# x, y and the intermediate x1 moved in fewer, larger transfers in a four-stage image pipeline

## The edit

- x1 of images 1 and later is stored to a DRAM tensor (`x1_dram`) by convolution group, 7 transfers an image, and is read back as rows by one transfer (`load_x1`). The copy in x2 is read from the same tensor, in place of SBUF, and follows the load of x1. Image 0 keeps the old way.
- Windows of x are loaded, from image 2 on, by 8 transfers of 16 partitions (one for each window row, over 20 windows) and one for either edge window; they wait for all groups at once. y of images 0 to 6 is stored by 6 such transfers and one for the last window.
- The order on SyncE, the waits and the counts of semaphores follow.

```diff
-        n_y = NBLK
+        n_y = OUT_ROWS + 1
+        n_x1st = NG + 1
+        n_xd = WIN + 2
...
+        def by_row(t, b, first, n):
+
+            one = t[bass.ds(b, 1), :, first:first + 1, :]
+            return bass.AP(tensor=one.tensor, offset=one.offset, ap=[[H * W, C], [OUT_ROWS * W, n], [1, W]])
+
+        def load_x_rows(sp, b):
+
+            sp.wait_ge(cA.s_dl, NG if is_int(b, 2) else at(NG, b))
+            for r in range(WIN):
+                sp.dma_start(cA.win[C * r:C * (r + 1), 1:NBLK - 1, :],
+                             by_row(x, b, window_row(1) + r, NBLK - 2)).then_inc(cA.s_win, 16)
+            for k in (0, NBLK - 1):
+                h0 = window_row(k)
+                lo, hi = max(h0, 0), min(h0 + WIN, H)
+                sp.dma_start(cA.win[(lo - h0) * C:(hi - h0) * C, k, :],
+                             x[bass.ds(b, 1), :, lo:hi, :].rearrange("b c h w -> (b h) c w")).then_inc(cA.s_win, 16)
...
+        def store_x1(sp, b, g):
+
+            sp.wait_ge(cA.s_out, at(NG, b, g + 1))
+            k0, kn = SPLIT_G[g]
+            k2 = min(k0 + kn, NBLK - 1)
+            out = (cA1 if is_int(b, 1) else cA).out
+            one = x1_dram[bass.ds(b, 1), OUT_ROWS * k0:OUT_ROWS * k2, :, :]
+            sp.dma_start(bass.AP(tensor=one.tensor, offset=one.offset,
+                                 ap=[[W, OP], [OP * W, k2 - k0], [1, W]]), out[:, k0:k2, :])\
+                .then_inc(s_x1st, 16)
+            if g == NG - 1:
+                first = FULL - (LAST_ROW + 1)
+                sp.dma_start(x1_dram[bass.ds(b, 1), FULL:H, :, :].rearrange("b h c w -> (b h c) w"),
+                             out[first * C:OP, NBLK - 1, :]).then_inc(s_x1st, 16)
+
+        def load_x1(sp, b):
+
+
+
+            if is_int(b, 1):
+                sp.wait_ge(s_keep, 16)
+                sp.wait_ge(s_DN, NCHK)
+            sp.wait_ge(s_x1st, at(16 * n_x1st, b))
+            sp.dma_start(x1[:, :, :], x1_dram[bass.ds(b, 1), :, :, :].rearrange("b h c w -> (b h) c w"))\
+                .then_inc(s_x1, 16)
...
         def keep_x1(sp, b):
 
 
@@ -296,9 +342,11 @@
             if is_int(b, 0):
                 sp.wait_ge(s_x1, x1_moved(1))
                 sp.wait_ge(s_x1_pool, 16 * n_x1_pool)
+                sp.dma_start(x2[:, :, :], x1[:, :, :]).then_inc(s_keep, 16)
             else:
                 sp.wait_ge(sC_bn, at(2, b, -1))
-            sp.dma_start(x2[:, :, :], x1[:, :, :]).then_inc(s_keep, 16)
+                sp.dma_start(x2[:, :, :], x1_dram[bass.ds(b, 1), :, :, :].rearrange("b h c w -> (b h) c w"))\
+                    .then_inc(s_keep, 16)
 
...
+        def y_rows(b, lo, hi):
+            return y[bass.ds(b, 1), :, lo:hi, :].rearrange("b c h w -> (b h) c w")
+
+        def store_y_last_row(sp, b):
+
+            sp.dma_start(y_rows(b, H - 1, H), cC.out[OP - C:OP, NBLK - 1, :]).then_inc(s_yrow, 16)
+
+        def store_y_rows(sp, b):
+
+            sp.wait_ge(cD.s_out, at(NG, b, NG))
+            sp.wait_ge(s_ycol, at(1, b, 1))
+            for r in range(OUT_ROWS):
+                sp.dma_start(by_row(y, b, r, NBLK - 1), cD.out[C * r:C * (r + 1), 0:NBLK - 1, :]).then_inc(s_y, 16)
+            first = FULL - (LAST_ROW + 1)
+            sp.dma_start(y_rows(b, FULL, H - 1), cD.out[first * C:OP - C, NBLK - 1, :]).then_inc(s_y, 16)
+
...
             if has_C:
                 for g in range(NG):
                     load_x2(sp, i - 1, g)
-            keep_x1(sp, i)
+            if is_int(i, 0):
+                keep_x1(sp, i)
             if nxt:
-                sp.wait_ge(s_keep, at(16, i, 16))
-                sp.wait_ge(s_DN, at(NCHK, i, NCHK))
-                for g in range(NG):
-                    rows_from_windows(sp, i + 1, g)
+                load_x1(sp, i + 1)
+            if not is_int(i, 0):
+                keep_x1(sp, i)
             if has_D:
-                store_y(sp, i - 2)
+                store_y_rows(sp, i - 2)
             store_x2(sp, i, 0)
             store_x2(sp, i, 1)
             if has_C:
                 windows_from_windows(sp, i - 1)
+                store_y_last_row(sp, i - 1)
+            if has_A:
+                store_x1(sp, i + 2, 0)
+                store_x1(sp, i + 2, 1)
+                store_x1(sp, i + 2, 2)
             if load:
-                for g in range(NG):
-                    load_x(sp, i + 3, g)
+                load_x_rows(sp, i + 3)
+            if has_A:
+                store_x1(sp, i + 2, 3)
+                store_x1(sp, i + 2, 4)
             store_x2(sp, i, 2)
+            if has_A:
+                store_x1(sp, i + 2, NG - 1)
             store_x2(sp, i, 3)
             store_x2_edges(sp, i)
...
                 elif c is cA and part == 0:
-                    dve.wait_ge(cA.s_win, at(16 * NBLK, b, -16 * NBLK))
+                    dve.wait_ge(cA.s_win, at(16 * n_xd, b, -16 * n_xd))
...
             if g == 0:
-                if c is cA and not is_int(b, 0):
-                    act.wait_ge(s_x1, x1_moved(b))
-                    if is_int(b, 2):
-                        act.wait_ge(s_x1_pool, 16 * n_x1_pool)
+                if c is cA and is_int(b, 2):
+                    act.wait_ge(s_x1, x1_moved(1))
+                    act.wait_ge(s_x1_pool, 16 * n_x1_pool)
+                elif c is cA and not is_int(b, 0) and not is_int(b, 1):
+                    act.wait_ge(s_x1st, at(16 * n_x1st, b, -16 * n_x1st))
                 if c is cC and is_int(b, 0):
-                    act.wait_ge(s_x1, x1_moved(2))
+                    act.wait_ge(s_x1st, 16 * n_x1st)
                 if c is cC:
                     wait(act, cD.s_win, at(16 * n_x3, b))
                     wait(act, s_ycol, at(1, b))
@@ -1243,15 +1313,18 @@
...
                 rows_from_windows(sp, 0, g)
-            for g in range(NG):
-                load_x(sp, 2, g)
+            load_x_rows(sp, 2)
+            for g in range(NG):
+                store_x1(sp, 1, g)
             cycles(sp, sp_cycle)
             for g in range(NG):
                 load_x2(sp, B - 1, g)
-            store_y(sp, B - 2)
+            store_y_rows(sp, B - 2)
             windows_from_windows_last(sp)
-            store_y(sp, B - 1, SP_Y)
-            sp.wait_ge(s_y, 16 * (n_y * B - windows_of(POOL_Y)))
+            store_y_last_row(sp, B - 1)
+            store_y(sp, B - 1, SP_Y, s_y_sp)
+            sp.wait_ge(s_y_sp, 16 * windows_of(SP_Y))
+            sp.wait_ge(s_y, 16 * n_y * (B - 1))
             sp.wait_ge(s_yrow, 16 * B)
 
```

More of the change, by code:

```diff
@@ L93, in build @@
 def build(nc, x, w0, b0, w2, w3, consts, y, rows_dram):
+    x1_dram = nc.dram_tensor("x1_dram", (B, H, C, W), mybir.dt.float32, kind="Internal").ap()
     f32, f32r = mybir.dt.float32, mybir.dt.float32r
@@ L209, in build @@
         s_x1 = sem("x1_rows_loaded")
+        s_x1st = sem("x1_stored")
         s_x1_pool = sem("x1_rows_0_loaded_by_pool")
@@ L232, in build @@
         s_yrow = sem("y_last_row_stored")
+        s_y_sp = sem("last_y_stored_by_sp")
         s_y_pool = sem("y_stored_by_pool")
@@ L255, in x1_moved @@
         def x1_moved(b):
-            return at(16 * n_x1, b, -16 * n_x1_pool)
+            return at(16, b, 16 * (n_x1 - n_x1_pool - 1))
+        def by_row(t, b, first, n):
[11 more added lines that the diff above has]
+                             x[bass.ds(b, 1), :, lo:hi, :].rearrange("b c h w -> (b h) c w")).then_inc(cA.s_win, 16)
         def load_x(eng, b, g):
@@ L267, in load_x @@
                 eng.wait_ge(s_zero, 2)
-            else:
-                done = cA.s_win
-                eng.wait_ge(cA.s_dl, NG if is_int(b, 2) else at(NG, b - 1, g + 1))
             k0, kn = SPLIT_G[g]
@@ L282, in rows_from_windows @@
             k0, kn = SPLIT_G[g]
-            out = (cA1 if is_int(b, 1) else cA).out
+            out = cA.out
             for k in range(k0, k0 + kn):
@@ L366, in windows_from_windows_last, with store_y @@
                 .then_inc(s_tail[-1], 16)
-        def store_y(sp, b, groups=range(NG), done=None):
-            done = done or s_y
+        def y_rows(b, lo, hi):
[9 more added lines that the diff above has]
+            sp.dma_start(y_rows(b, FULL, H - 1), cD.out[first * C:OP - C, NBLK - 1, :]).then_inc(s_y, 16)
+        def store_y(sp, b, groups, done):
             def rows(lo, hi):
-                return y[bass.ds(b, 1), :, lo:hi, :].rearrange("b c h w -> (b h) c w")
+                return y_rows(b, lo, hi)
             wait(sp, s_ycol, at(1, b, 1))
-            if 0 in groups:
-                sp.dma_start(rows(H - 1, H), cC.out[OP - C:OP, NBLK - 1, :]).then_inc(s_yrow, 16)
             for g in groups:
```

## What the kernel has to compute

```python
x = x + conv3x3(gn(x), w0) + b0         # A, zero padding
x = x + newton_schulz(gn(x), 5)         # B, each 128x128 channel as a matrix
x = x + conv3x3_circular(gn(x), w2)     # C, by FFT in the reference
x = x + mask(conv3x3(gn(x), w3))        # D, zero padding, last row and column are 0
# newton_schulz(W, n): X = W.T / (norm1(W) * norminf(W)); n times: X = X @ (2I - W @ X)
```

## Baseline

| | |
|---|---|
| time, median of 3 runs | 797.71 us (796.5 to 798.39) |
| time of the profiled execution | 802.89 us |
| its span | 801.1 us |
| TensorE (PE) busy | 625.7 us (78%) |
| VectorE (DVE) busy | 534.0 us (67%) |
| ScalarE (ACT) busy | 384.4 us (48%) |
| GpSimd (POOL) busy | 198.3 us (25%) |
| mean granted TensorE clock | 0.904 |
| hardware DMA queue | 87054 packets, 66.73 MB, 29.0% of 16 engines |
| chain that ended last, by engine | PE 40%, DVE 25%, SyncE's issuing (SPq) 17%, DMA 8% |

### Its profile

The page is one execution under the profiler, slowest core; times in us unless marked ns, Lnnn a source line. Parts: engine busy times, 40 slices in busy tenths (PEclk is TensorE's granted clock), DMA queues, the critical chain, the costliest instruction groups (busy, mean ns, idle before and its releaser), DMA issues.

```text
span 801.1 us, 11705 instructions
## 1 busy us (share of the span) xinstructions
PE 625.7 (78%) x3752; PEld 523.5 (65%) x3752; DVE 534.0 (67%) x1304; ACT 384.4 (48%) x559; POOL 198.3 (25%) x289
## 2 busy tenths in 40 slices
PE   0776689449995889949897689949997697997766
PEld 0555678348774778748775677748776576887544
DVE  3765685567874778756784778746884569647561
ACT  0333255315655357624666256734666243754542
POOL 5132123022321225211241224312241213210312
PEclk9997799869998899969999799979999698999888
DMA  5233013401442232411452132521332231513431
GB/s 147 50 104 96 17 40 98 137 16 49 113 160 58 74 82 90 149 53 53 112 168 65 48 100 74 167 60 57 73 112 90 69 82 36 161 39 72 129 96 52
DMA packets 88632, 69.11 MB, mean 86 GB/s; under 512 B 6974, under 2 KB 81630, under 8 KB 86654
## 3 DMA queue, kind: packets, MB, share of 16 engines
q1 hardware_dynamic: 87054, 66.73, 29.0%
q0 software_dynamic: 1536, 1.86, 0.9%
HBM read 23.46 MB, written 16.91 MB: 50 GB/s over the span
## 4 chain that ended last, share of the span: by engine, by line
PE 40%; DVE 25%; SPq 17%; DMA 8%; issue 5%; ACT 5%; POOL 0%; DVEq 0%; ACTq 0%
PE conv_ps L681 21%; SPq L286 13%; DMA x<-x 5%; DVE zl L935 5%; PE z L770 4%; PE z L761 3%; PE z L763 3%; PE z L765 3%; SPq L275 3%; DVE stB L607 2%; DVE bn_D L469 2%; PE z L756 2%; DMA x<-out_A 2%; ACT d_A L581 2%; PE spare_ps L781 1%
## 5 line engine op out<-in xcount | busy, mean ns | idle before, releaser
L935 DVE SCALAR_TENSOR_TENSOR zl<-z,zh 128x1024 fp32r<-128x1024 f32 x128 | 154.4, 1219 | 66.9 <-ACT zh L868 64.3
L761 PE MATMUL z<-zh 128*128 128x256 f32 x512 | 160.0, 312 | 14.5 <-DVE zl L935 14.5
L868 ACT ACTIVATE zh<-z 128x1024 fp32r<-128x1024 f32 x128 | 130.4, 1020 | 71.1 <-PE z L765 37.7
L763 PE MATMUL z<-zl,zh 128*128 128x256 f32 x512 | 151.9, 297 | 0.0
L765 PE MATMUL z<-zh,zl 128*128 128x256 f32 x512 | 151.5, 296 | 0.0
L761 PEld LDWEIGHTS z<-zh 128*128 128x128 f32 x512 | 106.0, 207 | 23.9 <-DVE zl L935 20.7
L681 PE MATMUL conv_ps<-d_A,w_D 128*96 128x512 f32 (+1 forms) x432 | 105.5, 394 | 16.9 <-DVE w_D L539 16.0
L681 PE MATMUL conv_ps<-d_C,w_C 128*96 128x512 f32 (+1 forms) x486 | 114.2, 382 | 0.7 <-issue 0.6
L681 PE MATMUL conv_ps<-d_A,w_A 128*96 128x512 f32 (+1 forms) x378 | 98.1, 410 | 14.8 <-DVE w_A L539 10.8
L763 PEld LDWEIGHTS z<-zl,zh 128*128 128x128 f32 x512 | 105.8, 207 | 1.1
L765 PEld LDWEIGHTS z<-zh,zl 128*128 128x128 f32 x512 | 105.3, 206 | 0.0
(11 more groups left out here) (182 smaller groups left out, 940.3 us busy)
## 6 DMA issues: line engine op xcount, KB each, us to landing
win_C<-rows_dram SPq DMA_DIRECT2D x40, 256.0 KB, 4.0
win_A<-x SPq DMA_DIRECT2D x132, 64.0 KB
x<-x SPq DMA_DIRECT2D x8, 1024.0 KB, 5.5
rows_dram<-x SPq DMA_DIRECT2D x32, 256.0 KB
y<-out_D SPq DMA_DIRECT2D x160, 48.0 KB
win_D<-out_C SPq DMA_DIRECT2D x7, 1056.0 KB, 6.8
x<-out_A SPq DMA_DIRECT2D x139, 48.0 KB
win_D<-out_C SPq DMA_DIRECT2D x14, 160.0 KB, 5.9
```

The source lines that it names most:

```text
L761: pe.matmul(z[s][:, m, :], zh[s][:, m, 0:128], zh[s][:, m, :], start=False, stop=True, skip_group_check=True)
L763: pe.matmul(z[s][:, m, :], zh[s][:, m, 0:128], zl[s][:, m, :], start=False, stop=True, skip_group_check=True)
L868: act.activation(zh[s][:, :, :], z[s][:, :, :], ACT.Copy, scale=ROOT[j]).then_inc(s_zh[s], 1)
L935: dve.scalar_tensor_tensor(zl[s][:, :, :], z[s][:, :, :], ROOT[j], zh[s][:, :, :].bitcast(f32), ALU.mult, ALU.subtract).then_inc(s_zl[s], 1)
```

## Expected

VectorE's wait for x1 rows, issued by SyncE after a copy, was taken to bound the kernel. 797.7 - 65.7 = 732.0 us, clock gain and exposed waits offsetting, plus 1 us: 733 us, range 720 to 750 us.

## Measured

The edit saved 8.3% of the run time.

The changed kernel takes 731.72 us (median of 4 runs, 727.03 to 740.99) against 797.89 us: a ratio of 0.9167, with a 95% interval of 0.9104 to 0.9229. It is clearly faster. One of the four executions, the 740.99 us, was in a slower state and is not in the ratio. The profiled execution took 734.72 us, with a span of 732.6 us and a mean granted TensorE clock of 0.952 (0.904 before).

The account below looks back on a forecast made before the run.

Parts of the forecast that it names:

- its two parts: Before the x1 rows: the 5.08 us copy of x1 into x2, then row transfers issued one per window, 422.7 to 439.5 us.
- the sum: Whole run: 797.7 - 65.7 = 732.0 us, clock gain and newly exposed waits set off, plus 1 us for the first cycle.
- That the wait goes whole: VectorE's wait for x1 rows before the next image's row statistics: all 65.7 us in 7 waits would vanish.
- 1 us for the first cycle: First cycle: 1 us added because load, copy and stores still come one after the other there.
- the early arrival: x1 rows there at about 423 us, at worst near 428 us; VectorE asks at about 434 us.
- the 11 us: Steady-cycle lead of the x1 rows, at about 423 us, over VectorE's demand at about 434 us.
- The 8.6 us: VectorE's wait for x1 rows in a steady cycle, about 8.6 us, used to place its demand at about 434 us.
- That the saved issues of x lie off the path: SyncE: saved issues of x and y are its own time, off the path once the x1 wait is gone.
- That the clock's gain is eaten by other waits: After the long wait: TensorE clock gains about 10 us in all; waits between TensorE, ScalarE and VectorE take as much.
- The way to the other side: 16-partition transfers make x windows or y's store late, beyond 8.6 us a cycle; 12 us late gives about 820 us.
- The prediction's rival: Slow 16-partition transfers of x or y make things late, about 820 us; chance of slower by over 0.2%: 0.03.
- That both parts of the x1 path matter: Head of the x1 chain: one 1 MB load from DRAM, and the 5.08 us copy into x2 no longer before it.

## Afterwards

### Why the prediction came out right, and which steps of it failed

The main cause of the gain is the route of x1. In the kernel before, VectorE stood 65.7 us in 7 waits for rows of x1 that SyncE could issue only after a copy of x1, one window at a time. With x1 alone sent through DRAM and loaded in one transfer, x and y left as they were, the kernel took 740.74 us against 796.88 us, a ratio of 0.9276; with x and y alone changed it took 834.07 us. The prediction named this wait, its size and its two parts, and put the time at 733 us; measured are 731.72 us. That the figure is so close is in part luck: 15.1 us of the wait stayed that were to go, and 18.2 us of VectorE's other idle time went, for which the sum had nothing net.

- **That the wait goes whole: 50.6 of the 65.7 us went.** The prediction had the rows in place some 11 us before VectorE asks for them in every cycle, and put down 1 us for the first cycle. Three things came out otherwise. The wait for image 0's rows is part of the 65.7 us, and the change leaves these rows on the old way: 2.4 us before, 3.6 us after. The first wait after that one, now behind the new load, fell only from 14.1 to 7.8 us; there VectorE asks 17.5 us after the last part of x2 is ready, in later cycles 22 us after it. The five later waits, 9.5 to 10.1 us each before, fell to 3.7 us together, but nothing is left of the early arrival: in one cycle of the changed kernel the load starts at 471.76 us, lands at 479.12 us, and VectorE had asked 1.1 us earlier.
- **Where the 11 us went: the load moved, the demand did not.** The 8.6 us that the prediction took for a steady wait is an average with image 0 in it; a steady one was 10.1 us, so VectorE asked at 431.8 us and not at 434 us. That is 22.1 us after x2 was ready (409.6 us), and in the changed kernel it is 21.9 us (456.2 and 478.1 us). But what used to start 7.7 us after x2 was ready (the copy, at 417.3 us) is now the load, and it starts 15.6 us after it. SyncE itself is late with the x2 store that comes before the windows of C (ready at 456.2 us, stored at 462.0 us): it waited until 450.5 us for the last group of conv A, and then issued the windows of x and the stores of x1 to DRAM. The store lands in 5.28 us and not 2.1 us, behind the windows of x. And the load takes 7.4 us where the copy took 5.1 us, beside the windows of C and the copy; one that ran alone took 4.79 us.
- **That the saved issues of x lie off the path: wrong for x, right for y.** With x put back to 22 transfers, and all else changed, the kernel took 741.62 us, 10 us more, and the intervals do not overlap (0.9254 to 0.9373 against 0.9104 to 0.9229). With y alone in strided transfers the kernel before took 797.84 us against 796.7 us. Once the long wait was gone, SyncE's queue stood on the chain at the end of a cycle. With x and y in their old transfers the x2 store waited 11 us in that queue, against 5.9 us in the changed kernel. But the gain in the queue is largely lost again as the store lands later (5.28 us against 2.06 us). In the kernel with only x put back, the time from x2 ready to the windows of C is longer by 3.2 us over the run, and VectorE's wait for x1 is no longer (14.8 us against 15.1 us). These sums are of one execution each, and those two took 737.07 and 734.72 us, 2.4 us apart; what makes up the rest of the 10 us stays open.
- **That the clock's gain is eaten by other waits: it was not.** Before, the granted clock was 0.63 in the 12 us after the long wait, between the two levels of 1.2 and 2.4 GHz, after 8 us in which TensorE had worked 0.35 us. In 12 us after a short one it was 0.86, and over the run 0.952 instead of 0.904; TensorE's busy time fell from 625.7 to 608.0 us for the same matmuls. The Trainium skill, in "TensorE: Matmul & The Clock Gate", Part 1, says that an idle TensorE is put back to half rate and that activity releases it; this trace agrees. VectorE's other idle time fell by 18.2 us (68.8 less 50.6), half of it in front of the last product (40.5 to 31.5 us). This is what made up for the 15.1 us of wait that stayed. That all of it comes from the clock was not shown by a run of its own.
- **The way to the other side was real.** The prediction's rival was that transfers of 16 partitions are slow enough to make things late. With x and y in such transfers and x1 as before, the kernel lost 37 us. In the five cycles that load windows of x, the windows of C were issued 10.5 to 11.2 us after x2 was ready, against 2.8 to 2.9 us in the kernel before. The excess is 40.0 us in all and about what the run lost. Two things about x changed there at once, though: the transfers are narrow, and they wait for all groups of conv A, so they start 5.5 us before x2 is ready, where the 22 old ones were all issued by then. How much either costs was not separated. With x1 in one load the same transfers of x gain 10 us.
- **That both parts of the x1 path matter held.** With the copy into x2 ahead of the one load the kernel took 762.35 us, and with the load cut into 22 transfers, but ahead of the copy, 769.15 us. Of some 66 us, either step alone loses 31 or 37 us again, about half. That the two losses add up was not tested.

What stays open is whether the windows of x could move behind the store of x2, which would free both the queue and the DMA engines, or start group by group as before; neither was tried.

### What to carry to other kernels

When a long wait is taken off, do not count the arrival of the new transfer from the old issue time. Go through what its issuing engine does ahead of it in the changed order, waits and added stores included, and what lies before it on the DMA engines: here the demand kept its place in the cycle, and the load came 8 us later in it than where the copy had started. Check also which of the waits in a total the change reaches at all (here not the one of image 0). Count a transfer's cost twice, as issue time and as time on the DMA engines: the same x loads gained 10 us in one kernel and cost 37 us in the other. They were fewer, narrower and later all at once, and the runs do not tell what each of the three is worth. A time forecast by removing one wait can be right by cancellation, so compare the wait that is left, not only the total.

### What the runs showed of the hardware

- Loads onto 16 partitions kept the DMA engines busy at a low rate. In the whole change the 10 us with the windows of x show a DMA share of 1.13 at 112 GB/s. With x in 22 transfers of up to 128 partitions such a stretch had a share of 0.27 at 77 GB/s (367 to 384 us of the kernel with x1 alone changed), in the first row below. The second row is of the changed kernel, with the 1 MB load of x1, the copy and windows of C in flight: a share of 1.04, but 337 GB/s. The queue's share for the run was 43.9% against 35.4% with x put back, for the same 74.07 MB. The Trainium skill, "SBUF — State Buffer", section "Door 1: The DMA port swizzle", says that a transfer's rate goes by how many SBUF ports its partitions reach, and gives 104 GB/s for partitions 0 to 15; the 112 GB/s here, for several such transfers and some others together, are near that.

```profile
367.00:384.00 17.00, 15.15 (x102) 12.73 (x101) 15.43 (x42) 9.98 (x17) 7.73 (x8) 1.00 0.27 77
```

```profile
471.00:479.00 8.00, 7.67 (x47) 6.04 (x46) 6.76 (x15) 5.81 (x10) 1.99 (x2) 1.00 1.04 337
```

- The issue of a transfer on SyncE had different prices: about 0.73 us for 48 KB of x1 rows from window to rows within SBUF, 0.61 us for a 64 KB window of x out of DRAM, 0.33 us for 160 KB in strided form, and 0.34 to 0.43 us for the 1 MB load of x1. Bytes do not set it.
- The 1 MB load of x1 took 4.79 us alone and 7.4 us with the windows of C and the copy in flight; the median of the whole change, over 7 such loads and 7 copies into x2 of the same size, was 9.1 us.
- From the issue of the last of the x2 stores (256 KB and two small edges) until all had landed it was about 2.1 us with x in 22 transfers, and right behind the strided windows of x 5.3 us (x1 in one load) and 8.5 us (x1 as before).
- Five executions of the changed kernel took 727.0 to 736.5 us, the shorter ones with the higher mean granted clock (0.959 at 727.0 us, 0.946 at 736.5 us). The kernel before varied as much: 13 executions took 793.9 to 802.5 us, with 0.913 and 0.906 at the two ends.
